# Four graph layers in one kernel: the counting sort's rank accumulator is doubled and its reading is moved by one group

### What does this kernel compute?

```python
def _L1_gnn_ref(x, edge_index, edge_attr, u, batch, W1, b1, W2, b2):
    n_nodes = x.shape[0]
    src = edge_index[0]
    sums = jax.ops.segment_sum(edge_attr, src, num_segments=n_nodes)
    cnt = jax.ops.segment_sum(jnp.ones((edge_attr.shape[0],), edge_attr.dtype), src, num_segments=n_nodes)
    v_e = sums / jnp.maximum(cnt, 1.0)[:, None]
    comb = jnp.concatenate([x, v_e, u[batch]], axis=1)
    h = jax.nn.relu(comb @ W1 + b1)
    return jax.nn.relu(h @ W2 + b2)
...
edge_index = jnp.stack([src, dst])
x = _layernorm(x + _L0_gnn_ref(x, edge_index, L0_gnn_W1, L0_gnn_b1, L0_gnn_W2, L0_gnn_b2), axis=-1)
x = _layernorm(x + _L1_gnn_ref(x, edge_index, edge_attr_64, L1_gnn_u, batch0, ...), axis=-1)
x = _layernorm(x + _L2_gnn_ref(x, src, dst, ...), axis=-1)
x = _layernorm(x + _L3_gnn_ref(x, node_type_4, edge_type_8, src, dst, ...), axis=-1)
```

### Which lines change?

There are two accumulators, in banks 3 and 0, which take turns by group. Each one is moved by two groups at a time: before group n's ranks are added, the accumulator gets the rest of group n-2 (`lo_bf`, after VectorE has read it) and all of group n-1 (`one_bf`, a matrix of ones). `oh_s` has five buffers instead of two, and VectorE's wait for the advance matmul is gone. The reading of a tile's last group moves behind the first compares of the next tile, and so behind the work between the tiles. A weight product that used bank 0 goes to `pair[1]`.

```diff
-        oh_s = [sb(f"oh_s{i}", [P, SUB, NT], BF16, A) for i in range(2)]
+        oh_s = [sb(f"oh_s{i}", [P, SUB, NT], BF16, A) for i in range(KS)]
...
-                    last = pe.matmul(bank[0][0:F, e * F:(e + 1) * F], rat[:, e, :], rat[:, e, :], start=True, stop=True)
+                    last = pe.matmul(pair[1][0:F, e * F:(e + 1) * F], rat[:, e, :], rat[:, e, :], start=True, stop=True)
...
-            acc = bank[3][:, 0:SUB * NT]
+            acc = [bank[i][:, 0:SUB * NT] for i in (3, 0)]
...
-            pe.matmul(acc, ones[0:1, :], flat(base[0:1]), start=True, stop=False, skip_group_check=True
-                      ).then_inc(a_init, 1)
+            for q in range(2):
+                pe.matmul(acc[q], ones[0:1, :], flat(base[0:1]), start=True, stop=False, skip_group_check=True
+                          ).then_inc(a_init, 1)
+
+            def behind(t, tp, k, back, m):
+                pe.matmul(acc[(tp + k) % 2], m[:], flat(oh_s[(k - back) % KS][:]), start=False, stop=False,
+                          skip_group_check=True)
 
             def phase_a(t, tp, first):
                 for k in range(KS):
                     n, q = t * KS + k, (tp + k) % 2
+                    if not (first and k < 2):
+                        pe.wait_ge(a_prod, n - 1)
+                        behind(t, tp, k, 2, lo_bf)
+                    if not (first and k == 0):
+                        behind(t, tp, k, 1, one_bf)
                     pe.wait_ge(a_oh, n + 1)
-                    pe.matmul(acc, up_bf[:], flat(oh_s[q][:]), start=False, stop=False, skip_group_check=True
+                    pe.matmul(acc[q], up_bf[:], flat(oh_s[k][:]), start=False, stop=False, skip_group_check=True
                               ).then_inc(a_pos, 1)
                     pe.wait_ge(a_od, n * 2 + 2)
                     for s in range(SUB):
                         last = pe.matmul(hist, oh_lo[q][:, s, :], oh_hi[q][:, s, :], start=False, stop=False,
                                          skip_group_check=True)
                     last.then_inc(a_red, 1)
-                    pe.wait_ge(a_prod, n + 1)
-                    pe.matmul(acc, lo_bf[:], flat(oh_s[q][:]), start=False, stop=False, skip_group_check=True
-                              ).then_inc(a_adv, 1)
...
+            v.memset(one_bf[:], 1.0).then_inc(pre, 1)
...
-            v.wait_ge(a_init, 1)
+            v.wait_ge(a_init, 2)
 
             def compare(t, tp, k, first):
                 q = (tp + k) % 2
                 n = t * KS + k
-                if not (first and k < 2):
-                    v.wait_ge(a_adv, n - 1)
-                TT(oh_s[q][:], spread_mid(iota_bf[:, 0:NT], SUB), spread(st_sh[tp][:, :, k], NT), ALU.is_equal
+                TT(oh_s[k][:], spread_mid(iota_bf[:, 0:NT], SUB), spread(st_sh[tp][:, :, k], NT), ALU.is_equal
                    ).then_inc(a_oh, 1)
...
-                TT(prod[q][:], bank[3][:, 0:SUB * NT].rearrange("p (s h) -> p s h", s=SUB), oh_s[q][:], ALU.mult
+                TT(prod[q][:], bank[3 - 3 * q][:, 0:SUB * NT].rearrange("p (s h) -> p s h", s=SUB), oh_s[k][:], ALU.mult
                    ).then_inc(a_prod, 1)
...
             def phase_a(t, tp, first):
                 v.wait_ge(a_st, t * 3 + 3)
+                compare(t, tp, 0, first)
+                if not first:
+                    positions(t - 1, 1 - tp, KS - 1, False)
                 if not isinstance(t, int) or t >= 2:
                     scattered(v, t, tp)
-                for k in range(KS):
+                for k in range(1, KS):
                     compare(t, tp, k, first)
-                    if k:
-                        positions(t, tp, k - 1, first)
-                positions(t, tp, KS - 1, first)
+                    positions(t, tp, k - 1, first)
 
             with_products(v, phase_a, side_rows)
-
+            positions(T - 1, 0, KS - 1, False)
```

More of the change, by code:

```diff
@@ L130, in gnn_program @@
         lo_bf = sb("lo_bf", [P, P], BF16)
+        one_bf = sb("one_bf", [P, P], BF16)
         marks = sb("marks", [P, 20])
@@ L288, in gnn_program @@
         l_out = [sem(f"l_b_out{i}") for i in range(2)]
-        a_st, a_col, a_cnt, a_sum, a_base, a_init, a_oh, a_od, a_pos, a_prod, a_adv, a_red, a_idx, a_hist, a_pre, a_done = [
+        a_st, a_col, a_cnt, a_sum, a_base, a_init, a_oh, a_od, a_pos, a_prod, a_red, a_idx, a_hist, a_pre, a_done = [
             sem("a_" + n) for n in ("staged", "key_column", "counted", "totals", "base", "start", "onehot", "onehot_dst",
-                                    "ranks", "prod", "advance", "hist_step", "index", "hist", "prefix", "indices")]
+                                    "ranks", "prod", "hist_step", "index", "hist", "prefix", "indices")]
         a_tab, a_end, a_ctm = sem("a_pair_tables"), sem("a_ends"), sem("a_count_sums")
@@ L896, in _ @@
             pe.wait_ge(cst_v, 3)
-            pe.wait_ge(pre, 5)
+            pe.wait_ge(pre, 6)
             def weights():
@@ L1180, in _ @@
             v.memset(before_i[:, 0:1], -1).then_inc(zeroed, 1)
-            v.wait_ge(pre, 5)
+            v.wait_ge(pre, 6)
             link = Link(v, ch_pre, 0)
@@ L1268, in weights @@
                 TT(w_rel[0:F, :, 0:F].rearrange("p e (h d) -> p e h d", h=H),
-                   bank[0][0:F, :].rearrange("p (e h d) -> p e h d", e=ET, h=H),
+                   pair[1][0:F, 0:ET * F].rearrange("p (e h d) -> p e h d", e=ET, h=H),
                    spread(pri[:].rearrange("p h e -> p e h"), HD), ALU.mult).then_inc(wprep, 1)
```

### What did one profiled run look like?

How to read it: one execution, slowest core, us unless ns; L and a number is a source line. 1 busy time by engine, 2 the same in 40 slices (tenths; PEclk the granted TensorE clock), 3 DMA queues, 4 the chain that set the end, 5 groups by cost and what they waited for, 6 DMA issues and landing times.

```text
span 16959.3 us, 125968 instructions
## 1 busy us (share of the span) xinstructions
PE 4718.1 (28%) x20806; PEld 3711.2 (22%) x20806; DVE 7118.2 (42%) x16320; ACT 1011.4 (6%) x4397; POOL 12669.8 (75%) x13050
## 2 busy tenths in 40 slices
PE   3222222221677877887600000000051000000002
PEld 2111111110577777777500000000030000000001
DVE  6544555544344444444511111111134555554556
ACT  0000000000000000000100000000031000000000
POOL 5777777777777777777677777777777777777776
PEclk7555555555555555555555555555575555555555
DMA  3322222222344444444222222222243333333332
GB/s 81 87 77 77 78 79 76 77 77 65 96 108 112 109 107 112 108 110 110 72 49 53 51 53 51 53 51 53 51 137 118 107 105 107 107 105 107 107 105 74
DMA packets 1464730, 1467.46 MB, mean 87 GB/s; under 512 B 727134, under 2 KB 1226293, under 8 KB 1464536
## 3 DMA queue, kind: packets, MB, share of 16 engines
q1 hardware_dynamic: 1029704, 830.45, 16.1%
q0 software_dynamic: 416960, 533.81, 13.4%
q10 hardware_dynamic: 18000, 102.41, 1.6%
HBM read 863.04 MB, written 602.69 MB: 86 GB/s over the span
## 4 chain that ended last, share of the span: by engine, by line
POOL 32%; issue 20%; DMA 13%; PE 6%; DVE 4%; ACT 1%; POOLq 0%; DVEq 0%; SPq 0%; ACTq 0%
POOL gat L643 30%; DMA gat<-tab_t,gi 9%; DMA gat<-tab_b,gi 4%; PE pair L1011 2%; DVE run_sb L1661 1%; PE bank L1000 1%; PE bank L988 1%; PE bank L1002 1%; POOL r L660 1%; DVE ub L1449 1%; PE pair L1110 1%; POOL start_rows L612 1%; ACT trow L830 0%; DVE pr L1681 0%; PE bank L990 0%
## 5 line engine op out<-in xcount | busy, mean ns | idle before, releaser
L600 POOL DMA_INDIRECT perm<-at,ag_idx x3125 | 3087.3, 988 | 1085.9 <-issue 952.2
L643 POOL DMA_INDIRECT gat<-tab_t,gi x3125 | 3025.0, 968 | 952.3 <-issue 797.5
L643 POOL DMA_INDIRECT gat<-tab_x,gi x3125 | 2981.8, 954 | 1001.6 <-issue 1001.6
L643 POOL DMA_INDIRECT gat<-tab_b,gi x3125 | 3018.4, 966 | 952.4 <-issue 899.3
L1032 PE MATMUL pair<-ident,tails 128*64 128x128 f32 (+1 forms) x20 | 4.9, 421 | 7949.2 <-DVE tails L1474 3998.7
L1011 PE MATMUL pair<-blk,ohb 128*128 128x65 f32 x7500 | 1762.9, 422 | 0.0
L1032 PEld LDWEIGHTS pair<-ident,tails 128*64 128x64 f32 (+1 forms) x20 | 3.1, 169 | 7950.9 <-DVE tails L1474 3999.5
L1584 DVE TENSOR_TENSOR run_sb<-p,gat 128x320 f32<-128x320 f32 x625 | 318.2, 509 | 3277.8 <-DMA gat<-tab_x,gi 3277.8
L1011 PEld LDWEIGHTS pair<-blk,ohb 128*128 128x128 f32 x7500 | 1645.1, 329 | 73.8 <-DVE ohb L1416 0.4
L1290 DVE TENSOR_TENSOR oh_s<-iota_bf,st_sh 128x490 bf16<-128x490 bf16 x625 | 417.6, 668 | 1708.9 <-DMA perm<-at,ag_idx 1706.6
L1681 DVE TENSOR_TENSOR pr<-gat,cur 128x320 f32<-128x320 f32 x625 | 306.2, 490 | 1554.4 <-DMA gat<-tab_t,gi 1554.4
(11 more groups left out here) (283 smaller groups left out, 9457.9 us busy)
## 6 DMA issues: line engine op xcount, KB each, us to landing
edge<-start_rows SPq DMA_DIRECT2D x250, 800.0 KB, 5.1
run<-run_sb SPq DMA_DIRECT2D x250, 800.0 KB
blk<-perm SPq DMA_DIRECT2D x750, 165.0 KB, 2.3
run<-run_sb SPq DMA_DIRECT2D x125, 900.0 KB
at<-in_edge_attr SPq DMA_DIRECT2D x625, 160.0 KB, 4.8
start_rows<-zeros ACTq DMA_DIRECT2D x125, 800.0 KB, 4.4
tab_t<-trow SPq DMA_DIRECT2D x98, 512.0 KB
perm<-at,ag_idx POOLq DMA_INDIRECT x3125
```

What stands on the lines that cost most here:

```text
L600: pool.indirect_dma_start(perm_d, rows(perm_d, ag_idx[tp][:, k, s:s + 1]), at[tp][:, s, k, :], None).then_inc(a_sc[tp], 16)
L643: pool.indirect_dma_start(gat[:, k, s, 0:width], None, table, rows(table, gi[tp][:, s, k:k + 1])).then_inc(g_in[k], 16)
```

### How fast was the old version?

| | us |
|---|---|
| time, median of 3 runs | 16984.34 (16980.42 to 16988.2) |
| the profiled execution's own time | 16961.09 |
| its span | 16959.3 |
| GpSimd busy in the span | 12669.8 (75%) |
| VectorE busy | 7118.2 (42%) |
| TensorE matmul busy | 4718.1 (28%) |
| stores of the scatter pass: busy | 3087.3 |
| GpSimd idle just before them | 1085.9 |

### What did the forecast say?

The prediction took GpSimd's 3,125 unchanged indirect stores to bound the scatter pass; +4.3 us at the first tile and perhaps 1 us for the opening matmul and memset made +5 on 16,984, so 16,989 us, range 16,974 to 17,006.

### What happened to the run time?

The edit cost 1.2% of the run time.

The changed kernel is slower: 17,189.03 us (median of 6 runs, 17,181.64 to 17,196.5) against 16,983.14 us before (6 runs, 16,977.64 to 16,991.2). The ratio is 1.0121, 95% interval 1.0108 to 1.0134, so +206 us. The forecast was 16,989 us.

The account below looks back on a forecast made before the run.

Parts of the forecast that it names:

- GpSimd's stores bound the pass: Scatter pass, 128.2 to about 4,178 us: GpSimd bounds it with 3,125 indirect stores, median 958 ns each.
- the 3,125 stores stay as they are: Scatter pass: nothing in the diff touches the stores, so they keep their price, 78 stores in 100 us, 1.29 us each.
- the wait of VectorE's compare for the advance matmul is off the path: Scatter pass: removing this wait gains nothing, as VectorE idles 46.6 us of a 100 us stretch ahead of its compare.
- The forecast's 3.5 us: VectorE's five operations for one group in the scatter pass, added up as 0.82 + 0.66 + 0.67 + 0.66 + 0.66.
- the third matmul costs nothing: Third accumulator matmul of each group: about 0.6 us on a mostly idle TensorE, off the path.
- the moved reading costs some 4 us at the first tile: End of first tile: last group's indices come behind the one-off work; 6.4 us of stores less 2.1 gives +4.3 us.
- The opening matmul and the memset: Start of the kernel: the second opening matmul and the memset add perhaps 1 us.
- The products between the tiles: Between the first 14 tiles: products could delay each tile's last indices, 3 us each, 42 us more, 17,031 us.

### Why was the prediction wrong?

The changed kernel took 17,189 us where 16,989 had been forecast (range 16,974 to 17,006), 1.21% slower than before where no change was expected.

- **That GpSimd's stores bound the pass: right.** The store at the end of the pass starts 205.6 us later (4,383.2 for 4,177.6 us), and the kernel's median grew by 205.9 us. In both traces GpSimd waits for VectorE's indices in two places only.
- **That the 3,125 stores stay as they are, so that nothing VectorE does while it is ahead can matter: this step failed, and it is the whole miss.** The forecast read the stores' price off the kernel before (a median of 958 ns, 78 stores in 100 us) and kept it for the changed one. But a store's length depends on which VectorE operation it meets: it grew from 988 to 1,053 ns on average, 3,087.3 to 3,291.5 us in sum, +204.2 us. The spread stood in the trace of the kernel before, where the mean was 988 ns at a median of 958 and 696 of the 3,125 stores took 1.0 to 1.3 us, nearly all of them while VectorE compared.
- **That the wait of VectorE's compare for the advance matmul is off the path and so can go without effect: right as to the path, wrong as to its effect.** It never delayed GpSimd's indices. But it bound in VectorE's own cycle, the five operations for one group: the first compare started 0.04 us behind the end of that matmul, which made the cycle 3.25 us instead of 3.17. (The forecast's 3.5 us added up five durations that overlap in the profile.) In the kernel before five stores fill two cycles (5 x 1.26 + 0.19 of hold-up = 6.5 us), and one in five starts about 0.55 us behind the `oh_s` compare, just ahead of the point at about 0.6 us from which the `oh_lo` compare holds a store for 0.64 us. With the cycle 0.08 us shorter that start falls beyond it. The held store then lasts so long that two stores fill the cycle (1.91 us from its start to the next and 1.26 from there, 3.17), so the next but one is caught as well: 374 stores, three a tile, at 0.639 us each. The kernel before with only this wait removed took 17,164.7 us, +196 us on the 16,968.9 us of the kernel before beside it; the changed kernel with only the wait put back took 16,983.3 us, ratio 1.0007 (0.9998 to 1.0017), and the 14 us that it lies above are not told from nothing.
- **That the third matmul costs nothing: right.** Added alone to the kernel before, it gave 16,973.5 us, ratio 1.0003 (0.9994 to 1.0013).
- **That the moved reading costs some 4 us at the first tile: right in kind.** Before, GpSimd stood idle for 10.9 us behind the 25th store, at the end of the first tile, and resumed at 171.8 us; after, it did so for 12.8 us behind the 20th and resumed at 168.3, with five more stores to do, 1.27 us each if none is held: +2.9 us for a forecast of 4.3. The opening matmul and the memset, put at 1 us, moved the first store by 0.3 us. The products between the tiles, the forecast's strongest way to a slower kernel, cost nothing: no third wait appears.

The main cause of the outcome is thus that GpSimd's stores are held while VectorE runs a compare with both inputs in SBUF, and that the removed wait, by shortening each cycle by 0.08 us, moved 374 stores into the longest hold-up, 0.64 us. That it is the second SBUF input was shown by taking it away: with the iota of the compares read from PSUM the changed kernel took 16,888.1 us, 0.9952 (0.9935 to 0.9968) of the kernel before, and the stores' sum fell to 3,000.6 us. The type of that input, which changed with it, is not what counts: in the one-off work a 3.40 us compare of two int32 inputs in SBUF held a store for 3.15 us, and a 3.41 us reduction of one input held none. So 87 us of the same hold-up (3,087.3 less 3,000.6) had been in the kernel before all along.

The Trainium skill states a rule for this in "SBUF — State Buffer", section "SBUF: two separate sides": VectorE with two SBUF inputs and a GpSimd operation that reads SBUF want the same pair of ports, and the one that comes second is blocked for the other's whole instruction. For the store the traces agree: one that starts just behind `oh_lo`, the compare of 0.82 us, is 0.64 us longer, one that starts late in it 0.05 us, and none is held when one input lies in PSUM. For VectorE they differ, and the measurement decides: in the kernel before, 249 `oh_lo` compares began less than 0.1 us behind the start of a 0.96 us store, and they took 0.83 us on average and 0.84 at most. A store also gets in between two such compares that follow on each other without a gap, since a start 0.55 us behind `oh_s` is free. Which access of the store needs the ports, its indices or its descriptors, no run here shows.

### What carries over to other kernels?

An engine with slack is not free of effect where GpSimd issues indirect DMAs: look at the spread of the stores' lengths (mean 988 at a median of 958), not only at what they wait for, and sort it by the VectorE operation that runs at their start. A fixed cycle on one engine and a fixed store on the other lock together, so that 0.08 us decided between a free store and one held for 0.64 us; here removing one wait, and nothing else, lost 196 us without GpSimd waiting more. What cured it was to take the shared resource out of the cycle, by keeping one operand of each compare in PSUM.

### What was not expected of the hardware?

The granted clock of TensorE in the scatter pass went from one level to the other. Windows from 500 to 4,100 us, the kernel before and then the changed one (busy us and count of PE, PEld, DVE, ACT, POOL; then PEclk, DMA share, GB/s):

```profile
500.00:4100.00 3600.00, 840.96 (x3976) 404.12 (x3976) 1804.93 (x2803) 84.45 (x460) 2749.06 (x2792) 0.50 0.27 78
```

```profile
500.00:4100.00 3600.00, 1173.17 (x4345) 339.18 (x4345) 1686.93 (x2679) 80.69 (x439) 2791.25 (x2656) 1.00 0.26 74
```

TensorE was granted 0.50 before (1.2 GHz) and 1.00 after (2.4 GHz), with the matmuls busy for 841 and 1,173 us of the 3,600. The kernel before with a third matmul, busy for 1,062 us there, stayed at 0.50; the changed kernel with the wait put back, busy for 1,223 us, was at 1.00. The kernels at the higher level have the change's two accumulator matmuls back to back ahead of the ranks, those at the lower do not; whether that decided the level was not tried apart. The higher clock bought nothing: the matmul that adds a group's ranks took 610 ns before and 589 after, on an engine that GpSimd's stores leave idle for most of the pass.
